# Routed experts: from masked products over all experts to tokens sorted by expert, with indirect stores

**Trace summary.** One profiled execution on the slowest core, in us unless ns is written; L12 is line 12 of the kernel. 1 busy time (PEld: TensorE's weight loads), 2 busy tenths in 40 slices (PEclk: granted clock), 3 DMA queues, 4 the chain that ended last, 5 costly groups with the idle time before them and its releaser, 6 DMA issues. The chain is left out here.

```text
span 3205.5 us, 53453 instructions
## 1 busy us (share of the span) xinstructions
PE 2978.2 (93%) x17968; PEld 2601.4 (81%) x17968; DVE 1991.4 (62%) x4781; ACT 1104.7 (34%) x1987; POOL 352.8 (11%) x350
## 2 busy tenths in 40 slices
PE   8689889869999949999996999999999999999998
PEld 7588888768888848888884788888888888888887
DVE  6456556555454437777767667676666667666665
ACT  1176767652222214343432223222222222222222
POOL 2222222100000022222211001010100001010100
PEclk9799999989999979999998999999999999999999
DMA  1499999930000046566651000000000000000000
GB/s 55 125 287 284 278 290 279 280 118 1 1 1 0 1 114 143 144 151 146 148 118 66 0 0 26 0 26 0 26 0 13 13 0 26 0 26 0 0 25 26
DMA packets 141727, 259.79 MB, mean 81 GB/s; under 512 B 8607, under 2 KB 101740, under 8 KB 136846
## 3 DMA queue, kind: packets, MB, share of 16 engines
q1 hardware_dynamic: 141614, 258.34, 28.7%
HBM read 143.08 MB, written 115.23 MB: 81 GB/s over the span
## 5 line engine op out<-in xcount | busy, mean ns | idle before, releaser
L1930 PE MATMUL gm_down<-gm_w,gm_hh 128*125 128x512 f32 x2048 | 722.3, 395 | 5.4 <-DVE gm_hl L68 5.4
L1892 ACT ACTIVATE gm_hid<-gm_up,gm_b 128x500 f32<-128x500 f32 x512 | 347.1, 678 | 990.9 <-PE gm_up L1921 937.7
L1931 PE MATMUL gm_down<-gm_w,gm_hl 128*125 128x256 f32 x2048 | 576.1, 281 | 0.0
L1930 PEld LDWEIGHTS gm_down<-gm_w,gm_hh 128*125 128x125 f32 x2048 | 379.8, 185 | 102.8 <-DVE gm_hl L68 9.9
L1921 PE MATMUL gm_up<-gm_xh,gm_w1h 128*128 x1024 | 403.8, 394 | 13.0 <-ACT gm_hid L1892 11.3
L1921 PE MATMUL gm_up<-gm_xl,gm_w1h 128*128 x1024 | 401.9, 392 | 0.0
L1921 PE MATMUL gm_up<-gm_xh,gm_w1l 128*128 x1024 | 400.1, 391 | 0.0
L1931 PEld LDWEIGHTS gm_down<-gm_w,gm_hl 128*125 128x125 f32 x2048 | 381.5, 186 | 2.9
L68 DVE TENSOR_TENSOR gm_hl<-gm_hid,gm_hh 128x500 fp32r<-128x500 f32 x512 | 347.8, 679 | 17.5
L1870 DVE SCALAR_TENSOR_TENSOR H<-gm_down,gm_gate,H 125x256 f32 x256 | 122.2, 481 | 374.4 <-PE gm_down L1931 374.4
L64 DVE CAST gm_hh<-gm_hid 128x500 fp32r<-128x500 f32 x512 | 242.3, 473 | 101.1 <-ACT gm_hid L1892 93.6
(11 more groups left out here) (280 smaller groups left out, 6076.2 us busy)
## 6 DMA issues: line engine op xcount, KB each, us to landing
rel_t<-at_ts SPq DMA_DIRECT2D x16, 2048.0 KB, 14.7
fe_stk<-z_pieces SPq DMA_DIRECT2D x16, 2048.0 KB, 16.1
at_bias<-rel_t SPq DMA_DIRECT2D x16, 2000.0 KB, 8.4
rel_t<-at_ts SPq DMA_DIRECT2D x16, 1024.0 KB, 9.9
at_bias<-rel_t SPq DMA_DIRECT2D x16, 1024.0 KB, 9.2
gm_raw<-in_gm_w SPq DMA_DIRECT2D x16, 1024.0 KB, 5.0
q_pieces<-at_qp SPq DMA_DIRECT2D x96, 128.0 KB, 7.2
k_pieces<-at_kp SPq DMA_DIRECT2D x96, 128.0 KB, 6.2
```

What stands on the lines that cost most here:

```text
L1892: nc.scalar.activation(hid[f % 2][:, :], up[f % 4][:, 0:CHUNK], ACT.Relu, bias=b1[:, ds(e, 1), f:f + 1].rearrange("p a f -> p (a f)")).the ...
L1930: nc.tensor.matmul(down[t][0:ROWS, :], hh[:, f, rows], w2[:, f, :, :].rearrange("p a d -> p (a d)"), start=(f == 0), stop=False)
L1931: last = nc.tensor.matmul(down[t][0:ROWS, 0:D], hl[:, f, rows], w2h[:, f, :], start=False, stop=(f == FT - 1))
```

**Starting point.**

- median of 3 runs: 3213.19 us (3210.93 to 3215.33)
- the profiled execution: its time, its span: 3207.36 us, 3205.5 us
- mean granted TensorE clock: 0.964 of full speed
- busy share of the span: TensorE, VectorE, ScalarE, GpSimd: 93%, 62%, 34%, 11%
- bytes moved by DMA: 259.79 MB, 81 GB/s over the span

**Computes.**

```python
def _L0_ffn_ref(x, router_w, router_b, weights1, bias1, weights2, bias2):
    x_flat = x.reshape(-1, d)                      # 4000 x 256
    logits = x_flat @ router_w.T + router_b        # 32 experts
    routed_idx = jnp.argmax(logits, axis=-1)
    def expert_mlp(w1, b1, w2, b2):                # 256 -> 64 -> 256
        h = jax.nn.relu(x_flat @ w1 + b1)
        return jax.nn.relu(h @ w2 + b2)
    y_all = jax.vmap(expert_mlp)(weights1, bias1, weights2, bias2)
    return y_all[routed_idx, jnp.arange(n)].reshape(b, k, d)

h = _L0_tok_ref(x, ...)
h = h + _L0_attn_ref(_layernorm(h), ...)
h = h + _L0_ffn_ref(_layernorm(h), ...)            # the routed experts
h = h + _L1_attn_ref(_layernorm(h), ...)
h = h + _L1_ffn_ref(_layernorm(h), ...)
```

**Change tried.** Only the chosen expert is computed. The routed stage now has two blocks:

1. Four chunks of 1000 tokens are normalised, transposed and routed. Products of the one-hot choice with a triangle of ones give each token its rank within its expert, and GpSimd stores the 32 tiles of normalised rows, each with its token number, into a DRAM table with a region for each expert, by indirect stores of 125 rows. At most 128 zero rows per region are written beforehand from the first stage (4 transfers on the SyncE queue).
2. VectorE works out a table of 63 slots (first row, expert, which rows count). For each slot SyncE reads the two numbers into registers, loads 128 rows and the expert's weights; TensorE transposes twice, makes two fp32 products into 64 hidden rows and one into 256 outputs; GpSimd stores the 128 rows by token number with an indirect store that drops rows out of bounds. When all are stored, 8 plain loads bring the result back by token, and VectorE adds it to H and takes the row statistics.

The three-fold splits, the mask products and the preloaded split weights of this stage are gone. The diff, cut (removed lines of the routed stage are those of the kernel above):

```diff
@@ -322,7 +323,7 @@
...
-def stage_attention(nc, io, H, mv, rstd, ident):
+def stage_attention(nc, io, H, mv, rstd, ident, rows_d):
...
-            sp.wait_ge(cleared, 1)
+            sp.wait_ge(cleared, 2)
             for skew in skews:
                 sp.dma_start(skew.pads(), bias1[0][:, :, 0:P - 1, :]).then_inc(padded, 16)
+            for e in range(0, E0, 8):
+                sp.dma_start(rows_d[e * CAP:(e + 8) * CAP, :].rearrange("(e p) c -> p e c", p=CAP)[0:P, :, :], empty[:, :].unsqueeze(1).broadcast_to([P, 8, XW])).then_inc(padded, 16)
...
         def preclear():
             pool = nc.gpsimd
+            pool.memset(empty[:, :], 0.0).then_inc(cleared, 1)
             pool.memset(bias1[0][:, :, 0:P - 1, :], -MASKED).then_inc(cleared, 1)
...
@@ -400,6 +404,7 @@
         with Stage(nc, "aw") as weights:
             w = weights.sb("w", [P, DK, 4, D])
+            empty = weights.sb("empty", [P, XW])
...
-                sp.wait_ge(padded, 16 * 2)
+                sp.wait_ge(padded, 16 * (2 + E0 // 8))
                 for n in range(-1, B - 1):
...
+RT = 8
+RCH = TILES // RT
+CAP = 4096
+XW = 272
+WW = 2 * H0 + D + 4
+SLOTS = (B * S + E0 * (P - 1)) // P
+def stage_routed(nc, io, H, mv, rstd, ident, rows_d):
...
+        tri, ones = sb("tri", [P, 2 * P]), sb("ones", [P, 2, P], BF16)
...
+        xin, xT = [sb(f"xin{i}", [P, XW]) for i in range(4)], [sb(f"xT{i}", [P, DK, P]) for i in range(2)]
+        wt, hid, y = [sb(f"wt{i}", [P, WW]) for i in range(4)], [sb(f"hid{i}", [P, P]) for i in range(2)], [sb(f"y{i}", [P, D]) for i in range(3)]
+        back = [sb(f"back{i}", [P, CTILES, D]) for i in range(3)]
+        y_d = nc.dram_tensor("routed_rows", (B * S, D), F32).ap()
...
+            @block.gpsimd
+            def _(pool):
+                for s in range(2):
+                    nc.gpsimd.memset(xn[s][:, :, D:XW], 0.0).then_inc(cleared, 1)
+                pool.wait_ge(cleared, 2)
+                for s in range(2):
+                    nc.gpsimd.memset(hid[s][H0:P, :], 1.0).then_inc(cleared, 1)
+                for t in range(TILES):
+                    j, i = divmod(t, RT)
+                    if i == 0:
+                        pool.wait_ge(placed, PLACE * (j + 1))
+                    nc.gpsimd.indirect_dma_start(rows_d, bass.IndirectOffsetOnAxis(slot[0:ROWS, t:t + 1], 0), xn[j % 2][0:ROWS, i, :], None).then_inc(scattered[j % 2], 16)
             @block.vector
             def _(dve):
+                v, r = nc.vector, slice(0, ROWS)
+                flat = lambda t: t[r, :].unsqueeze(1).broadcast_to([ROWS, RT, E0])
+                wide = lambda t: t[r, :].unsqueeze(2).broadcast_to([ROWS, RT, E0])
+                def normalise(j):
+                    since(dve, xt_mm, j - 1)
+                    since(dve, scattered[j % 2], 16 * RT * (j // 2))
+                    for t in range(RT):
+                        normalise_rows(nc, H, mv, rstd, xn[j % 2][r, t, 0:D], j * RT + t).then_inc(xn_done, 1)
+                    v.tensor_copy(xn[j % 2][r, :, D:D + 1].bitcast(U32), token[r, j * RT:(j + 1) * RT].unsqueeze(2)).then_inc(xn_done, 1)
+                def choose(j):
+                    n = j * CHOOSE
+                    dve.wait_ge(logit_mm, j + 1)
+                    v.tensor_tensor(logit[r, :, :], logit_ps[r, :, :], flat(br), ALU.add).then_inc(chosen, 1)
+                    dve.wait_ge(chosen, n + 1)
+                    v.tensor_reduce(best[r, :], logit[r, :, :], AX.X, ALU.max).then_inc(chosen, 1)
+                    dve.wait_ge(chosen, n + 2)
+                    v.tensor_tensor(logit[r, :, :], logit[r, :, :], wide(best), ALU.is_equal).then_inc(chosen, 1)
+                    dve.wait_ge(chosen, n + 3)
+                    v.tensor_tensor(logit[r, :, :], logit[r, :, :], flat(index[:, 0:E0]), ALU.mult).then_inc(chosen, 1)
+                    dve.wait_ge(chosen, n + 4)
+                    v.tensor_reduce(best[r, :], logit[r, :, :], AX.X, ALU.min).then_inc(chosen, 1)
+                    dve.wait_ge(chosen, n + 5)
+                    since(dve, rank_mm, j - 1)
+                    v.tensor_tensor(hot[j % 2][r, :, :], flat(index[:, 0:E0]), wide(best), ALU.is_equal).then_inc(chosen, 1)
+                def find(j):
+                    n = j * PLACE
+                    dve.wait_ge(rank_mm, j + 1)
+                    v.tensor_tensor(place[r, :, :], rank_ps[r, :, :], flat(base), ALU.add).then_inc(placed, 1)
+                    dve.wait_ge(placed, n + 1)
+                    v.tensor_tensor(place[r, :, :], place[r, :, :], hot[j % 2][r, :, :], ALU.mult).then_inc(placed, 1)
+                    v.tensor_tensor(base[:, :], base[:, :], total_ps[:, 0:E0], ALU.add).then_inc(placed, 1)
+                    dve.wait_ge(placed, n + 3)
+                    v.tensor_reduce(slotf[r, :], place[r, :, :], AX.X, ALU.add).then_inc(placed, 1)
+                    dve.wait_ge(placed, n + 4)
+                    v.tensor_copy(slot[r, j * RT:(j + 1) * RT], slotf[r, :]).then_inc(placed, 1)
...
+                normalise(0)
+                for j in range(RCH):
+                    if j + 1 < RCH:
+                        normalise(j + 1)
+                    choose(j)
+                    find(j)
...
+                def ranks_in(j):
+                    pe.wait_ge(chosen, CHOOSE * (j + 1))
+                    since(pe, placed, PLACE * j)
+                    hots, every = hot[j % 2][0:ROWS], ones[0:ROWS, 1, :]
+                    for t in range(RT):
+                        for k in range(t + 1):
+                            nc.tensor.matmul(rank_ps[0:ROWS, t, :], ones[0:ROWS, 0, 0:ROWS] if k == t else every[:, 0:ROWS], hots[:, k, :], start=(k == 0), stop=(k == t))
+                    for t in range(RT):
+                        last = nc.tensor.matmul(total_ps[:, 0:E0], every, hots[:, t, :], start=(t == 0), stop=(t == RT - 1))
+                    last.then_inc(rank_mm, 1)
+                pe.wait_ge(loaded, 16 * 6)
+                pe.wait_ge(made, 2)
+                xt_in(0)
+                for j in range(RCH):
+                    logits_in(j)
+                    if j + 1 < RCH:
+                        xt_in(j + 1)
+                    ranks_in(j)
+        with nc.Block() as block, ExitStack() as banks:
...
+            @block.sync
+            def _(sp):
+                sp.wait_ge(tabled, TABBED)
+                for got in scattered:
+                    sp.wait_ge(got, 16 * TILES // 2)
+                for s in range(SLOTS):
+                    row = sp.value_load(first_row[0:1, s:s + 1], min_val=0, max_val=E0 * CAP - P)
+                    since(sp, turned_mm, s - 3)
+                    since(sp, aimed, s - 3)
+                    sp.dma_start(xin[s % 4][:, :], rows_d[ds(row, P), :]).then_inc(x_loaded[s % 4], 16)
+                    expert = sp.value_load(owner[0:1, s:s + 1], min_val=0, max_val=E0 - 1)
+                    since(sp, relued, s - 3)
+                    since(sp, down_mm, s - 3)
+                    sp.dma_start(wt[s % 4][:, :], io["rt_w"][ds(expert, 1), :, :].rearrange("o p c -> p (o c)")).then_inc(w_loaded[s % 4], 16)
+                for got in y_stored:
+                    sp.wait_ge(got, 16 * SLOTS // 3)
+                y_v = y_d.rearrange("(t p) d -> p t d", p=ROWS)
+                for j in range(NCHUNK):
+                    since(sp, h_done, 2 * (j - 2))
+                    sp.dma_start(back[j % 3][0:ROWS, :, :], y_v[:, j * CTILES:(j + 1) * CTILES, :]).then_inc(back_loaded[j % 3], 16)
+            @block.gpsimd
+            def _(pool):
+                for s in range(SLOTS):
+                    pool.wait_ge(y_done, s + 1)
+                    pool.wait_ge(aimed, s + 1)
+                    nc.gpsimd.indirect_dma_start(y_d, bass.IndirectOffsetOnAxis(target[:, s:s + 1], 0), y[s % 3][:, :], None,
+                                                 bounds_check=B * S - 1, oob_is_err=False).then_inc(y_stored[s % 3], 16)
...
+                def step(ins):
+                    nonlocal steps
+                    steps += 1
+                    ins.then_inc(table, 1)
+                    dve.wait_ge(table, steps)
...
+                step(v.tensor_scalar(owned[r, 0, :], ends[r, 1, :], index[r, SLOTS:SLOTS + 1], None, ALU.is_le))
+                v.tensor_reduce(col(E), owned[r, 0, 0:E0 - 1], AX.X, ALU.add).then_inc(table, 1)
+                steps += 1
+                step(v.tensor_tensor(owned[r, 1, :], owned[r, 0, :], blocks[r, 0, :], ALU.mult))
+                step(v.tensor_reduce(col(PREV), owned[r, 1, 0:E0 - 1], AX.X, ALU.add))
+                step(v.tensor_scalar(owned[r, 0, :], ids[r, :], col(E), None, ALU.is_equal))
...
+                for k, c in enumerate((ROW, E, LOW, HIGH)):
+                    steps += 1
+                    v.tensor_scalar(diag[r, k, 0:SLOTS], ident[r, 0:SLOTS], col(c), None, ALU.mult).then_inc(table, 1)
+                dve.wait_ge(table, steps)
+                dve.sem_inc(made, 1)
+                dve.wait_ge(spread_mm, 1)
```

(214 more changed lines are left out.)

137 lines of the change are left out of this document (54 added, 83 removed).

**Forecast.** TensorE bounded the old routed stage; latencies, SyncE and GpSimd in series set the new one: 110 + 15 + 183 + 40 = 348 us against 449, gaining 100. Zero rows cost about 6, giving 3119 us, range 3045 to 3205.

**After the run.** New time over old: 0.9693, so faster.

The changed kernel takes 3114.42 us (median of four runs, 3112.95 to 3115.86) against 3214.26 us for the kernel before (four runs): a ratio of 0.9693, 95% interval 0.9681 to 0.9705, and by the medians 99.8 us less. The forecast was 3119 us with a range of 3045 to 3205.

The account below looks back on a forecast made before the run.

Parts of the forecast that it names:

- What sets the slots: Routed stage, slots: SyncE's register reads and loads and the freeing of weight buffers; 2.9 us a slot, 63 at 183 us.
- the ring: Slots: rings of four overlap loads, but a weight buffer comes free only after the slot two later was turned.
- The sum: Whole kernel: routed stage 348 us against 449, a gain of 100, zero rows costing about 6; 3119 us.
- Routing and table: Routed stage's start: about 110 us up to the last indirect store, then 15 us for the slot table.
- The 1.5 us per indirect store: Routing: estimate for each of a chunk's eight indirect stores, which partly add to the chunk's about 13 us.
- The logit products: Routing: 16 logit products per chunk take 4.5 us at the row's 0.28.
- The two waits for the stores: Routing: from the third chunk on, each normalising waits for the stores of the chunk two before.
- Return: Routed stage's end: 16 pairs of tiles at about 2.1 us of VectorE and the first load make 40 us.
- Zero rows: Ahead of the first stage's inputs: 4.5 MB, where 2 MB took 9 us, cost about 6 us.

**Why the prediction came out near, and where a step of it was wrong.**

**The cause of the gain.** The routed stage fell from 450.6 to 338.3 us because the work of 32 experts per token is gone: the old stage kept TensorE busy for all of 391 us of its chunk loop at full clock, and the new one keeps it busy for 220 us of its 338, at half clock (0.51 on average). All other stages together became 17.6 us longer in the profiled executions, and so the kernel gained 99.8 us by the medians (3214.26 to 3114.42).

**What sets the slots: the step that failed.** The prediction held that little would be left for TensorE, and that SyncE's two register reads and two loads, with the ring of four weight buffers, would make a slot 2.9 us. A slot, 128 rows of one expert, took 2.6 us, and TensorE set it: busy 165 of 170 us at a granted clock of 0.50. With the weight loads left out of 59 of 63 slots the stage stayed at 338.8 us; with half of the transposes and hidden products left out instead it fell to 322.4 us; with both left out to 301.8 us. The figure was close by luck, because the two limits are close: SyncE's own work takes 2.35 us a slot when TensorE is shortened (it then waits 1.4 us in all for weight buffers, against 18.5 in the changed kernel over the same stretch), so the limit that was predicted was also mis-sized, and the ring was no part of it. The 63 slots took 174 us from the first load to the first load of the return, where 183 were predicted. The sum had no term for TensorE in the slots; it needed a price for the fp32 products at 1.2 GHz, which the old rows at 2.4 GHz do not have.

**Why the clock was low.** It fell ahead of the slots, and not only where TensorE waited. These are windows from the start of the routed stage (us; busy time and count of TensorE, weight loads, VectorE, ScalarE, GpSimd; granted clock, DMA share, GB/s):

```profile
700.00:705.00 5.00, 0.35 (x2) 0.38 (x3) 3.54 (x13) 0.00 (x0) 0.00 (x0) 0.50 0.08 20
712.00:718.00 6.00, 6.00 (x31) 6.00 (x31) 2.30 (x6) 0.00 (x0) 0.00 (x0) 0.50 0.00 0
720.00:722.00 2.00, 2.00 (x34) 2.00 (x34) 0.74 (x2) 0.82 (x1) 0.00 (x0) 1.00 0.00 0
723.00:726.00 3.00, 3.00 (x16) 3.00 (x16) 0.00 (x0) 0.00 (x0) 2.51 (x2) 0.50 0.12 28
726.00:806.00 80.00, 33.69 (x232) 33.17 (x232) 17.54 (x51) 3.80 (x4) 35.74 (x31) 0.50 0.20 54
```

In the second and fourth row TensorE is busy throughout and the clock is 0.50 all the same. It was not granted back in the slots either, although the records show TensorE busy 97% there. With six bf16 products more per slot the mean clock was 0.95 and the stage 10.8 us shorter. The Trainium skill, in "TensorE: Matmul & The Clock Gate", section "Part 1: The HAM clock gate (the "warmup" mystery)", says that the throttled state is the default and that activity releases it. The added products agree with that; the slots without them, at 0.50 for 170 us of nearly unbroken work, do not, and the measurement decides. What in the fp32 groups leaves it low, their type or their spacing, was not settled.

**Routing and table: right in the wait, the sum not fully worked out.** Predicted were 110 us to the last indirect store and 15 us for the table. From the stage's square root at 695.7 us it was 107 us to the end of the last store, and 14 us more to the first load of a slot. The terms given (four chunks of 13 us and 32 stores of 1.5) make 100 us end to end, and the other 10 had no term; in the trace the first store starts 27 us after the square root, 6 of them before the first normalising. The 1.5 us per indirect store had no row behind it and met the measured 1.49 by luck. The logit products were priced at 0.28 us each, the mean of one instruction, but a product has two and they overlap: the 4.5 us a chunk lie near the 4.1 us of busy time in the old kernel, and the changed kernel, at its lower clock, took 6.2. The two waits for the stores cost 29.9 us, as the prediction said that normalising would wait for them: with four row buffers instead of two the stage took 311.8 us and the kernel 3094.4 us.

**Return: right.** Predicted were 40 us for the first load and 16 pairs of tiles on VectorE at 2.1 us. Measured were 42 (from the first load at 990.7 us to the last statistics at 1032.8): 6.5 us to the first addition, then 2.2 us a pair.

**Zero rows: right in kind, too small.** For the zero rows that are written ahead of the first stage's inputs 6 us were predicted, and 9.4 measured in that stage. The row behind it, 2 MB in 9 us, would make 20 us for 4.5 MB, and how 6 came of it was not worked out. With the four transfers moved behind that stage's inputs it ended at 106.8 us instead of 116.4, and the kernel took 3106.8 us.

**What was not in the sum.** The features stage took 5.9 us longer in the profiled execution, and the attention stage 1.9. With the same instructions the attention stage varied from 577.6 to 586.5 us among the profiled executions of the kernels tried, so its 1.9 us say nothing. The features stage took 577.2 to 585.0 us in all seven kernels with sorted experts and 574.4 in the one profile of before. Of this, 2.2 us stand at its start in each of the seven: TensorE's first instruction there starts 11.3 us after the square root instead of 9.1, and in the changed kernel VectorE's first two normalisations take 10.3 us instead of 8.1. Why they do, and whether the change caused the rest, stays open. In the profiled executions the routed stage was 10 us shorter than predicted (338 against 348), and the zero rows and the later stages together 11 us longer (17.6 against 6), so the errors cancelled, which is luck; the 5 us left between the forecast and the measured median are about what the profiled execution of before, 3207 us, lies below its own median.

**What to carry to other kernels.**

When sparse work replaces dense work on an engine, price what remains at the lower clock as well: a loop of short fp32 products can be bound by TensorE at 1.2 GHz where the old loop was bound at 2.4, and a few more products may even shorten it. Look for rings that are drained by indirect stores: here two more buffers were worth 26 us of a stage of 338. Transfers that nobody needs soon still delay what is queued behind them: 4.5 MB of zeros ahead of 16 KB of inputs cost 9 us.

**What the runs showed of the hardware.**

- Indirect stores of 125 rows of 1088 bytes took GpSimd 1.2 us each and started every 1.49 us; those of 128 rows of 1024 bytes, with a bounds check, took 0.97 us.
- Reading a register from SBUF was cheap on SyncE: a read of 0.27 us and 0.15 us of register work, within the 1.1 us from one load's issue to the next. The line's own view of the changed kernel (count; ns min, median, max):

```profile
L1081 SPq TENSOR_LOAD <-rt_first_row x63: 262/273/482, 815.6 to 976.5; - x63
L1081 SPq FUSED_REGOPS  x63: 152/152/188, 816.1 to 976.8; - x63
```

- The Trainium skill, in "DMA: Bandwidth & Descriptors", section "Latency and other measured facts", gives `tensor_load`, such a read, a floor of about 600 ns; these rows, at 273 ns, differ, and the measurement decides.
- Adding 390 products to a stage made it 10.8 us shorter in the one execution measured, with the clock in its slots at 0.95 instead of 0.50.
